# Expert stage: normalised tiles in PSUM, the eps addition on VectorE, transposes with one buffer, one padding tile left out

### What is the reference?

```python
h = _layernorm(x + attn_out, ln1_g, ln1_b)          # (8192, 256) tokens
assign = jnp.max(top_i, axis=-1)                    # top_i: the two best experts
for e in range(E):
    he = jax.nn.gelu(flat @ w1[e].T + b1[e], approximate=False)
    oe = he @ w2[e].T + b2[e]
    out = jnp.where((assign == e)[:, None], oe, out)
moe = _layernorm(h + out, ln2_g, ln2_b)
result = x + _layernorm(moe)                        # x: residual, no gain or bias in this norm
```

### What was edited?

The two normalised tiles of a pair go to PSUM (`n1_p`, `n2_p`, one buffer each) where before they had two SBUF buffers each. The bank that the second transposes used is given to them, and each kind of transposes has one bank, with waits to match. VectorE adds eps to the variances at the end of its iteration, and does gain, bias and their statistics ahead of the sum with the second layer's output. ScalarE does the first normalisation last in its iteration. The second tile of the last pair, which is all padding, is neither fetched nor sent.

```diff
-        sum_b, n1_b, hb_b, n2_b = (s2, x0), (s1, x1), (h, x1r), (xn, xb)
+        sum_b, hb_b = (s2, x0), (h, x1r)
+        n1_p, n2_p = (pZ[:, n, :].rearrange("p (r d) -> p r d", r=2) for n in range(2))
 # TensorE
-                    pe.wait_ge(rows_in[j % SLOTS], 32 * (j // SLOTS + 1))
-                    if j >= 2:
-                        pe.wait_ge(rT_sb, j - 1)
-                    transposes(pWt if j % 2 == 0 else pVt, slots[j % SLOTS], KC).then_inc(rT_ps, 1)
+                    pe.wait_ge(rows_in[j % SLOTS], 32 * (j // SLOTS + 1) - (16 if j == TILE_PAIRS - 1 else 0))
+                    if j >= 1:
+                        pe.wait_ge(rT_sb, j)
+                    transposes(pWt, slots[j % SLOTS], KC).then_inc(rT_ps, 1)
...
-                    if j >= 2:
-                        pe.wait_ge(gT_sb, j - 1)
-                    transposes(pZ[:, j % 2, :].rearrange("p (c r t) -> p c r t", c=2, r=2), g_b[j % 2], KC).then_inc(gT_ps, 1)
+                    if j >= 1:
+                        pe.wait_ge(gT_sb, j)
+                    transposes(pVt, g_b[j % 2], KC).then_inc(gT_ps, 1)
 # ScalarE
-                j = it - M4
-                if 0 <= j < TILE_PAIRS:
-                    act.wait_ge(nm_ok, it - 2 - M3 + 1)
-                    if j >= 2:
-                        act.wait_ge(hb2_ok, j - 1)
-                    norm_rows(n1_b[j % 2], sum_b[j % 2], nm_m[:, past, 0, :], rs_m[:, past, 0, :]).then_inc(n1_ok, 1)
                 j = it - M2
...
                 j = it - M6
                 if 0 <= j < TILE_PAIRS:
                     act.wait_ge(nm_ok, it - 2 - M3 + 1)
-                    if j >= 2:
-                        act.wait_ge(sum_ok, j - 1)
-                    norm_rows(n2_b[j % 2], hb_b[j % 2], nm_m[:, past, 1, :], rs_m[:, past, 1, :]).then_inc(n2_ok, 1)
+                    if j >= 1:
+                        act.wait_ge(sum_ok, j)
+                    norm_rows(n2_p, hb_b[j % 2], nm_m[:, past, 1, :], rs_m[:, past, 1, :]).then_inc(n2_ok, 1)
...
+                j = it - M4
+                if 0 <= j < TILE_PAIRS:
+                    act.wait_ge(nm_ok, it - 2 - M3 + 1)
+                    if j >= 1:
+                        act.wait_ge(hb2_ok, j)
+                    norm_rows(n1_p, sum_b[j % 2], nm_m[:, past, 0, :], rs_m[:, past, 0, :]).then_inc(n1_ok, 1)
 # VectorE
-                    v.tensor_tensor(out_b[j % 2], n2_b[j % 2][:], slots[j % SLOTS][:, :, DM:2 * DM], ALU.add).then_inc(sum_ok, 1)
+                    v.tensor_tensor(out_b[j % 2], n2_p, slots[j % SLOTS][:, :, DM:2 * DM], ALU.add).then_inc(sum_ok, 1)
+                j = it - M5
+                if 0 <= j < TILE_PAIRS:
+                    dve.wait_ge(n1_ok, j + 1)
+                    v.tensor_tensor(n1_p, n1_p, ln2_g[:].unsqueeze(1).to_broadcast([P, 2, DM]), ALU.mult).then_inc(l2g_ok, 1)
+                    dve.wait_ge(l2g_ok, j + 1)
+                    if j >= 2:
+                        dve.wait_ge(n2_ok, j - 1)
+                    v.tensor_tensor(hb_b[j % 2][:], n1_p, ln2_b[:].unsqueeze(1).to_broadcast([P, 2, DM]), ALU.add).then_inc(hb2_ok, 1)
+                    dve.wait_ge(hb2_ok, j + 1)
+                    statistics(hb_b[j % 2], st_f, bn2_ok, bn2, mv_m[:, it % 4, 1, :, :]).then_inc(mv_ok, 1)
                 j = it - M3
...
-                j = it - M5        # the same block with n1_b in SBUF stood here
...
+                if it < TILE_PAIRS + M5:
+                    lo, hi = stages(it)
+                    dve.wait_ge(mv_ok, sum(b - a_ for a_, b in (stages(n) for n in range(M3, it + 1))))
+                    if it - 4 >= M3:
+                        dve.wait_ge(rs_ok, it - 4 - M3 + 1)
+                    v.tensor_scalar(var_m[:, it % 4, lo:hi, :], mv_m[:, it % 4, lo:hi, :, 1], EPS, None, ALU.add).then_inc(var_ok, 1)
 # GpSimd
-                pool.wait_ge(mv_ok, sum(b - a_ for a_, b in (stages(n) for n in range(M3, it + 1))))
...
-                g.tensor_tensor(var_m[:, it % 4, lo:hi, :], mv_m[:, it % 4, lo:hi, :, 1], eps[:, 0:2 * (hi - lo)].rearrange("p (a r) -> p a r", r=2),
-                                ALU.add).then_inc(var_ok, 1)
...
-                if 0 <= j < TILE_PAIRS:
+                if 0 <= j < TILE_PAIRS - 1:
                     send(j, 1)
-                if it < TILE_PAIRS:
+                if it < TILE_PAIRS - 1:
                     fetch(it, 1)
```

More of the change, by code:

```diff
@@ L911, in _ @@
                         act.wait_ge(f1_ps, j - 1)
-                    copy(rT[j % 2][:], (pW, pV)[j % 2][:, :].rearrange(t4, c=2, r=2)).then_inc(rT_sb, 1)
+                    copy(rT[j % 2][:], pW[:, :].rearrange(t4, c=2, r=2)).then_inc(rT_sb, 1)
                 j = it - M2
@@ L917, in _ @@
                         act.wait_ge(f2_ps, j - 1)
-                    copy(gT[j % 2][:], pZ[:, j % 2, :].rearrange(t4, c=2, r=2)).then_inc(gT_sb, 1)
+                    copy(gT[j % 2][:], pV[:, :].rearrange(t4, c=2, r=2)).then_inc(gT_sb, 1)
+                j = it - M4
[4 more added lines that the diff above has]
+                    norm_rows(n1_p, sum_b[j % 2], nm_m[:, past, 0, :], rs_m[:, past, 0, :]).then_inc(n1_ok, 1)
         @block.vector
@@ L1259, in _ @@
                     statistics(sum_b[j % 2], st_c, bn_ok, bn, mv_m[:, it % 4, 0, :, :]).then_inc(mv_ok, 1)
-                j = it - M5
-                if 0 <= j < TILE_PAIRS:
[L1262 to L1269, removed]
+                if it < TILE_PAIRS + M5:
[4 more added lines that the diff above has]
+                    v.tensor_scalar(var_m[:, it % 4, lo:hi, :], mv_m[:, it % 4, lo:hi, :, 1], EPS, None, ALU.add).then_inc(var_ok, 1)
         @block.gpsimd
@@ L1484, in _ @@
                     rescale(it - 1)
-                if 0 <= j < TILE_PAIRS:
+                if 0 <= j < TILE_PAIRS - 1:
                     send(j, 1)
-                if it < TILE_PAIRS:
+                if it < TILE_PAIRS - 1:
                     fetch(it, 1)
             for n in range(2):
-                pool.wait_ge(out_sent[n], 16 * TILE_PAIRS)
+                pool.wait_ge(out_sent[n], 16 * TILE_PAIRS - 16 * n)
 def kernel(**inputs):
```

### Where does the old version spend its time?

The page is one execution under the profiler, slowest core; times in us unless marked ns, Lnnn a source line. Parts: engine busy times, 40 slices in busy tenths (PEclk is TensorE's granted clock), DMA queues, the critical chain, the costliest instruction groups (busy, mean ns, idle before and its releaser), DMA issues.

```text
span 1823.9 us, 29957 instructions
## 1 busy us (share of the span) xinstructions
PE 1505.6 (83%) x8149; PEld 1174.9 (64%) x8150; DVE 1354.6 (74%) x2416; ACT 995.3 (55%) x2116; POOL 1353.0 (74%) x1433
## 2 busy tenths in 40 slices
PE   2899999999999999999999999999853324887771
PEld 1677667777777777777777777777632213665550
DVE  2333448888888888888888888888898855566664
ACT  2465656666666666666666666666421111454542
POOL 3354448888888888888888888888754515588886
PEclk9899999999999999999999999999975556999996
DMA  3000100000011100000111000001100022233331
GB/s 106 13 18 18 35 18 24 30 30 29 29 35 42 39 29 29 29 29 29 35 45 36 29 29 29 29 29 35 41 18 23 23 110 64 80 104 107 111 99 39
DMA packets 55866, 78.43 MB, mean 43 GB/s; under 512 B 6541, under 2 KB 48192, under 8 KB 55424
## 3 DMA queue, kind: packets, MB, share of 16 engines
q1 hardware_dynamic: 46496, 50.17, 8.4%
q0 software_dynamic: 9312, 27.54, 5.0%
HBM read 52.26 MB, written 26.48 MB: 43 GB/s over the span
## 4 chain that ended last, share of the span: by engine, by line
PE 54%; DVE 20%; issue 9%; POOL 8%; ACT 5%; DMA 2%; DVEq 1%; SPq 0%; POOLq 0%; ACTq 0%
PE pX L492 7%; PE pZ L492 6%; PE pX L619 6%; PE pY L507 6%; DVE pX L1020 5%; PE pY L492 4%; DVE cx L986 4%; PE pW L612 3%; PE pZ L518 3%; PE pZ L592 2%; PE pY L483 2%; POOL spread L410 2%; PE pZ L516 2%; POOL out L1460 2%; DVE spread L972 2%
## 5 line engine op out<-in xcount | busy, mean ns | idle before, releaser
L410 POOL TENSOR_TENSOR spread<-qkv,pr 128x2048 f32<-128x2048 f32 x58 | 274.4, 4732 | 11.8 <-POOL pr L1400 10.9
L418 DVE TENSOR_TENSOR em<-em,bc 128x1024 f32<-128x1024 f32 x32 | 130.6, 4080 | 80.2 <-ACT em L741 80.2
L741 ACT ACTIVATE em<-pY,ncum 128x128 f32<-128x128 f32 x512 | 138.4, 380 | 60.9 <-PE pY L507 60.9
L1020 DVE SCALAR_TENSOR_TENSOR pX<-xs,conv_w,pX 128x256 f32<-128x256 f32 x384 | 159.0, 481 | 15.9 <-ACT pX L849 14.7
L972 DVE TENSOR_TENSOR spread<-qkv 128x2048 f32 (+1 forms) x64 | 151.2, 2363 | 10.0 <-issue 7.9
L979 DVE TENSOR_REDUCE sc<-spread 128x128 f32<-128x2048 f32 x64 | 146.4, 2288 | 2.2
L986 DVE TENSOR_REDUCE cx<-spread 128x256 f32<-128x2048 f32 x64 | 145.7, 2277 | 2.7 <-POOL spread L410 2.5
L518 PE MATMUL pZ<-dtx,em 128*128 128x64 f32 x1024 | 144.2, 264 | 0.0
L507 PEld LDWEIGHTS pY<-upto,da 128*128 128x128 f32 x1024 | 135.6, 192 | 5.0 <-issue 0.3
L518 PEld LDWEIGHTS pZ<-dtx,em 128*128 128x128 f32 x1024 | 136.7, 195 | 0.0
L507 PE MATMUL pY<-upto,da 128*128 128x128 f32 x1024 | 135.9, 276 | 0.0
(11 more groups left out here) (319 smaller groups left out, 4195.9 us busy)
## 6 DMA issues: line engine op xcount, KB each, us to landing
xa<-in_x SPq DMA_DIRECT2D x32, 256.0 KB, 2.8
xr<-in_x SPq DMA_DIRECT2D x32, 256.0 KB, 3.2
rows_d<-x SPq DMA_DIRECT2D x32, 256.0 KB, 2.2
x1r<-rows_d SPq DMA_DIRECT2D x32, 256.0 KB, 3.1
rows_d<-h SPq DMA_DIRECT2D x32, 256.0 KB, 2.2
qkv<-in_w SPq DMA_DIRECT2D x2, 2048.0 KB, 10.4
w_in<-in_w_in SPq DMA_DIRECT2D x1, 1288.0 KB, 5.4
out<-y,idx POOLq DMA_INDIRECT x72, 2.6
```

The source lines that it names most:

```text
L410: engine.tensor_tensor(weigh[:, r, :, :].rearrange("p (h d) s -> p h d s", d=AD), vals[:, ring_of(p.unit(B2)), :, :].rearrange("p o (h d) ...
L418: engine.tensor_tensor(em[:, r, :, :], em[:, r, :, :], bc[:, r, :].unsqueeze(1).to_broadcast([P, NH, P]), ALU.mult).then_inc(m_ok[r], 1)
L741: ins = nc.scalar.activation(em[:, r, hd, :], pY[:, hd // 4, (hd % 4) * P:(hd % 4 + 1) * P], ACT.Exp, bias=ncum[:, r, hd:hd + 1])
L1020: ins = v.scalar_tensor_tensor(xT_v[:, b, :, :], xs[:, b, :, k:k + P], conv_w[:, b, k:k + 1], xT_v[:, b, :, :], ALU.mult, ALU.add)
```

### What were the times without the change?

| what | value |
|---|---|
| median of three runs | 1822.25 us (1821.96 to 1822.31) |
| the profiled execution: its time, its span | 1825.67 us, 1823.9 us |
| 1720 to 1760 us: PE, DVE, ACT, POOL busy | 31.75, 25.41, 19.67, 33.42 of 40 us |
| 1560 to 1824 us: the eps addition on POOL (L1471) | 37 instructions, 11.7 us, mean 317 ns |
| 1560 to 1824 us: sends (L1460) | 72 instructions, 85.9 us, mean 1193 ns |

### Faster or slower?

The kernel now needs 1.1% less time.

The changed kernel took 1803.79 us (median, 1803.36 to 1804.51) against 1822.28 us for the kernel before on the same chip: a ratio of 0.9893, 95% interval 0.9880 to 0.9905. That is faster by 18.5 us and inside the forecast range.

A forecast was written before the change was run, and what follows sets the result against it. GpSimd was taken to bound most of the expert stage at 7.33 us per iteration. Saving 17.6 us over 21 iterations, about 3 us in the drain and about 1 us for the dropped send gave 1801 us, between 1793 and 1815.

The forecast's parts named there:

- GpSimd sets the pace, and TensorE's loop becomes the bound near 6.49 us: Expert stage: GpSimd's 7.33 us per iteration falls to about 6.2, TensorE's loop then bounds; 21 iterations save about 17.6 us.
- A PSUM operand ends both stretches: GpSimd's sends and power operations, lengthened beside VectorE's SBUF additions, lose 0.45 and 0.40 us once VectorE reads PSUM.
- Eps is worth 0.28 us per iteration: Moving the eps addition off GpSimd saves its 0.2 us, about 0.28 us with the step to it.
- The drain gives 3 us, the dropped send 1 us: Draining the last tiles, with shorter sends and no eps addition, may save another 3 us; the dropped send about 1 us.
- The feared slower way: ScalarE's second normalisation waits for the single PSUM buffer, adding 1.1 us per iteration: near 1828 us; chance of slower 0.06.

### Why the time came out near the forecast, and where the reasoning failed

The main cause, shown: in most of the expert stage GpSimd set the pace, at 7.33 us per iteration, of which about 0.85 us was stretch: its instructions started while VectorE worked on two SBUF operands (0.42 us in sends, 0.29 in powers, 0.09 in eps additions, 0.05 in fetches; worked out as the durations beyond 1.03, 1.04, 0.21 and 0.98 us from the 10th to the 31st power operation). After the change that stretch is 0.00 us and the eps addition is off GpSimd, whose own work falls below 6.48 us, at which TensorE's loop (transposes, copy, two layers) takes over. Over 21 iterations the trace shows 153.9 us before and 136.0 us after; those 17.9 us are nearly all of the 18.5 us by which the medians differ. The two profiled executions differ by 22.0 us in span, in good part because the one of the kernel before took 3.4 us more than the median; 3.7 us of the 22.0 lie ahead of the 10th power.

- "GpSimd sets the pace, and TensorE's loop becomes the bound near 6.49 us": right. After the change GpSimd waits 0.2 to 0.5 us for VectorE in most iterations, and the chain that ended last runs over TensorE's layers. That the bound fell on 6.49 us is partly luck. The figure was read from one pair of powers (1603.29 and 1609.78 us) as the pace before results are sent, but sends begin at 1585.52 us in that trace (and the last fetch starts at 1766.66 us, not with the 31st power), and TensorE's transposes came every 6.36 us there (seven turns from 1565.18 to 1609.70 us). With the tiles in SBUF and the rest of the change they came every 6.40 us, and with PSUM tiles every 6.49 us; why is not shown.
- "A PSUM operand ends both stretches": right. With the new order but SBUF tiles and eps on GpSimd, the kernel took 1812.67 us, with sends of 1.24 us on average; the same with PSUM tiles took 1805.92 us, with sends of 1.03 us and 6.53 us per iteration. The Trainium skill, "SBUF — State Buffer", "Who interferes with whom", says that a VectorE instruction with two SBUF inputs contends with a GpSimd instruction that reads SBUF, and one with at most one SBUF input, outside the two-port modes, doesn't. The trace agrees: a power that starts under a sum of a PSUM and an SBUF tile takes 1.04 us, one under a bias addition in SBUF took 1.44 us.
- That the gain needs this operand, which the forecast took for granted when it counted the stretches as the price of SBUF operands: wrong. I expected 1812 to 1817 us of the change with the tiles left in SBUF. That kernel took 1802.41 us, which can't be told from the whole change; GpSimd still paced it, at 6.48 us, but with 0.29 us of stretch per iteration instead of 0.85. The stretch of before was a coincidence held in place by waits. VectorE's sum waited for a send to land and started 2.57 us after that send's start (1728.38 to 1730.95); GpSimd started its next send 2.65 us after the same start (1731.03), so the sum ran into it, in each of the six iterations from 1723.58 to 1760.50 us for instance, and 3 us later the bias addition ran into the power.
- "Eps is worth 0.28 us per iteration": too small for eps alone. Moved alone, it gave 14.1 us, or 0.75 us per iteration, because the sum then stopped waiting for the landing and the stretches shrank too. The addition was itself stretched at times in the kernel before (0.32 us on average, 0.21 us alone). On top of PSUM tiles it gave nothing that can be told, since 7.33 less the 0.85 us of stretch is 6.48 us already: with PSUM tiles and eps on GpSimd the ratio to the kernel before was 0.9895, with eps on VectorE 0.9893. VectorE's order alone gave 8.0 us by moving the bias addition away from the power. The parts don't add: what is left of the change without eps and PSUM (12.0 us) and eps alone (14.1 us) sum to 26.1 us, together they gave 22.2 us, since both take away the same stretch: 0.47 us per iteration was left with the first, 0.27 with the second, 0.29 with both.
- "The drain gives 3 us, the dropped send 1 us": mis-sized, the one term of the sum that hardly came. From the 31st power to the last send's start it took 51.6 us before (1763.67 to 1815.23) and 51.3 us after (1742.11 to 1793.41). GpSimd had been behind before, and caught up once it had nothing more to fetch; the timeline of GpSimd in the kernel before shows it:

```profile
1769.28 1.03 POOL L1474 TENSOR_TENSOR rs_m<-var_m,half 128x4 f32<-128x4 f32 x1
...
1773.46 1.52 POOL L1474 TENSOR_TENSOR rs_m<-var_m,half 128x4 f32<-128x4 f32 x1
```

  After 1763.67 these are 5.6 and 4.2 us per iteration. After the change GpSimd wasn't behind, and the next one came 6.6 us later (1748.68), after a wait of 3.0 us. So part of the per-iteration gain had been paid back already in the old drain. This is why the forecast, 1801 us, was 2.8 us low. With the tiles left in SBUF GpSimd was still behind (6.48 us against TensorE's 6.40), and there the same part took 48.4 us, 3.2 us less than before: the forecast's drain came in the kernel in which GpSimd still set the pace.
- The feared slower way, ScalarE's second normalisation held up behind the single PSUM buffer, didn't come: an iteration takes 6.48 us after the change. ScalarE does wait about 0.3 to 0.5 us for the sum, and that fits into the time until TensorE's next transposes, for which its copy then waits too (0.48 us before the copy at 1718.32 us).

What stays open: how much of the 4 us between VectorE's order alone (8.0 us) and all of the change but eps and PSUM (12.0 us) is the dropped tile, ScalarE's order or the single transposes buffers wasn't tried apart; in the traces 3.8 us lie between their drains (51.6 and 47.8 us) and 0.9 us between their 21 iterations. Whether SBUF tiles (ratio 0.9882) are really faster than PSUM tiles (0.9893) can't be told, as the intervals overlap.

### What carries over to other kernels?

When two engines slow each other at fixed points of a loop, look for the wait that ties one's start to the other's events: moving a step, or a small instruction that breaks the tie, may do as much as changing where the data lies. With PSUM operands the conflict was gone: in both kernels that had them, powers on 128x4 elements that began under VectorE's additions and multiplications with such an operand took 1.03 to 1.04 us. An order that happens to miss it may meet it again, as a run with a third result buffer showed (7.23 us per iteration: the collision had only moved to another wait). Price a part of a change by what it lets go as well as by its own time, and cap the sum at the next engine's loop, read over many turns and not from one.

### What did the hardware show that I had not expected?

The stretch can be read off two rows. A GpSimd instruction that starts while VectorE adds or multiplies two SBUF tiles grows by what that operation has left, less 0.13 to 0.16 us: 0.61 us left gave +0.45 (send), 0.53 gave +0.40 (power), 0.45 gave +0.30 (send), 0.33 gave +0.20 (power), 0.27 gave +0.14 (fetch). A VectorE operation that starts after the GpSimd instruction left the latter as it was: with eps on VectorE, the new order and SBUF tiles, the sum at 1701.48 us, inside a send that started at 1701.18 us, cost the send nothing (1.02 us). The Trainium skill, "SBUF — State Buffer", "Who interferes with whom", has issue order decide which of the two blocks. The rows agree for GpSimd as the later one, and indirect sends and fetches are held up like the power, which I had seen in the trace of before only for sends. For VectorE as the later one they don't: that sum took 0.68 us, and in the same kernel 18 operations on two SBUF tiles that began inside a power took 0.68 to 0.69 us, as others did.
